# Macaron block on eight cores: seven matmuls without a reader removed, and one down projection issued later

### What is the reference?

```python
x = x + 0.5 * ffn(layernorm(x));  x = x + attn(layernorm(x));  x = x + 0.5 * ffn(layernorm(x))

def ffn(x):                                   # 16 experts of width 64, the best 2 per token, and a shared one
    scores = softmax(x @ Wg.T)
    cw = one_hot(top2(scores)) * scores       # weight of each expert, 0 for those not taken
    h = gated(einsum('td,edh->teh', x, W1))   # gated(y): u, g = halves of y; u * silu(g)
    return einsum('te,teh,ehd->td', cw, h, W2) + gated(x @ Ws1) @ Ws2

def attn(x):                                  # 16 heads of 8, causal, rotary q and k
    q, k, v = rotate(x @ Wq.T + bq), rotate(x @ Wv.T + bv), x @ Wk.T + bk
    return softmax(mask(q @ k.T / sqrt(128))) @ v @ Wo.T + bo
```

### Which lines change?

In the list of TensorE, the first half's down projection of unit 0 moves from behind `turned_mask` to behind `other_up(0, 4)`, the last up product of that half. The six calls of `fill`, seven matmuls of 128x128 by 128x512 in all, leave the attention. The other engines' lists stay as they are.

```diff
--- before.py
+++ after.py
@@ -561,13 +561,13 @@
             other_up(0, 2, bank=1)
             gate_up(0, 3, bank=0)
             turned_mask(bank=2)
-            ffn_down(0, 0, bank=3)
             features(1, bank=5)
             other_up(0, 3, bank=4)
             gate_up(0, 4, bank=2)
             logits(1, bank=0)
             weights_t(0, bank=6)
             other_up(0, 4, bank=7)
+            ffn_down(0, 0, bank=3)
             spread_weights(0, 1, bank=1)
             gate_up(1, 0, bank=2)
             spread_weights(0, 2, bank=6)
@@ -601,23 +601,18 @@
             ffn_down(1, 4)
             select(0, banks=(2, 0, 1, 4))
             values_in(0, bank=5)
-            fill(2, bank=3)
             max_scores(0, 0, 0, 0, bank=6)
             max_scores(0, 0, 1, 0, bank=2)
-            fill(1, bank=0)
             features(3, bank=5)
             max_scores(0, 1, 0, 0, bank=0)
             queries(1, bank=4)
             max_scores(0, 1, 1, 0, bank=6)
-            fill(1, bank=2)
             less_maximum(0, 0, bank=5)
-            fill(1, bank=0)
             max_scores(0, 2, 0, 0, bank=2)
             max_scores(0, 2, 1, 0, bank=0)
             scores(0, 0, 0, 0, bank=4)
             keys_in(1, bank=6)
             less_maximum(0, 1, bank=7)
-            fill(1, bank=4)
             scores(0, 0, 0, 1, bank=2)
             max_scores(0, 3, 0, 0, bank=4)
             scores(0, 1, 0, 0, bank=0)
```

### What does the profiler show before the change?

The page is one execution under the profiler, slowest core; times in us unless marked ns, Lnnn a source line. Parts: engine busy times, 40 slices in busy tenths (PEclk is TensorE's granted clock), DMA queues, the critical chain, the costliest instruction groups (busy, mean ns, idle before and its releaser), DMA issues.

```text
span 110.7 us, 3299 instructions; the slowest of 8 cores (107.1 to 110.7 us)
## 1 busy us (share of the span) xinstructions
PE 101.8 (92%) x1289; PEld 88.1 (80%) x1293; DVE 76.9 (69%) x206; ACT 64.9 (59%) x125; POOL 46.8 (42%) x92
## 2 busy tenths in 40 slices
PE   5988829999999989999999999999989999999991
PEld 5968719999999977677777786966568989999991
DVE  0379396393576668999999989996066477947452
ACT  5145934389176036189775767889957399960200
POOL 6653692068559702436344214137234255440000
PEclk9999995999999999999999999999999999999999
DMA  3899997200000000000000000000000000000101
GB/s 65 160 188 299 314 222 132 59 0 6 0 0 3 3 6 0 6 0 0 0 6 6 0 0 6 0 6 0 0 3 6 0 0 0 6 0 0 47 0 47
DMA packets 2558, 4.42 MB, mean 40 GB/s; under 512 B 368, under 2 KB 1520, under 8 KB 2416
## 3 DMA queue, kind: packets, MB, share of 16 engines
q1 hardware_dynamic: 2400, 4.16, 16.1%
q10 hardware_dynamic: 144, 0.07, 0.2%
HBM read 3.96 MB, written 0.26 MB: 38 GB/s over the span
## 4 chain that ended last, share of the span: by engine, by line
PE 60%; DVE 12%; ACT 9%; DMA 6%; issue 6%; POOL 2%; SPq 2%; DVEq 0%; ACTq 0%; POOLq 0%
PE ps L353 19%; PE ps L381 13%; DMA probs_b<-in_w_up 6%; PE ps L505 5%; PE ps L455 5%; PE ps L486 4%; DVE neg_max L1330 3%; PE ps L344 3%; ACT probs_b L1017 3%; PE ps L515 2%; DVE neg_max L1329 2%; PE ps L392 2%; PE ps L470 1%; PE ps L463 1%; POOL rstd L827 1%
## 5 line engine op out<-in xcount | busy, mean ns | idle before, releaser
L353 PE MATMUL ps<-xf_parts,up_parts 128*128 128x256 f32 x216 | 33.7, 298 | 1.3 <-ACT act L992 0.5
L353 PEld LDWEIGHTS ps<-xf_parts,up_parts 128*128 128x128 f32 x216 | 28.5, 195 | 2.2 <-ACT act L992 0.7
L381 PE MATMUL ps<-c_downs,hid 128*128 128x128 f32 x144 | 19.5, 281 | 2.1 <-issue 2.1
L381 PEld LDWEIGHTS ps<-c_downs,hid 128*128 128x128 f32 x144 | 18.0, 195 | 2.5 <-issue 2.3
L803 POOL TENSOR_TENSOR hid<-product,spread 128x512 f32<-128x512 f32 x10 | 12.7, 1283 | 11.5 <-ACT spread L984 9.8
L1332 DVE TENSOR_REDUCE neg_max<-ps 128x2 f32<-128x768 f32 (+1 forms) x16 | 16.4, 1083 | 0.5 <-PE ps L463 0.4
L1017 ACT ACTIVATE probs_b<-ps 128x1024 f32<-128x1024 f32 (+1 forms) x16 | 14.3, 946 | 3.0 <-PE ps L486 3.0
L992 ACT ACTIVATE act<-ps 128x512 f32<-128x512 f32 (+1 forms) x20 | 10.6, 560 | 6.3 <-PE ps L353 5.3
L1256 DVE TENSOR_TENSOR product<-ps,act 128x512 f32<-128x512 f32 x16 | 10.9, 687 | 3.7 <-PE ps L353 3.5
L455 PE MATMUL ps<-stacked 32*128 32x256 f32 (+1 forms) x96 | 11.3, 311 | 0.3 <-ACT probs_a L1017 0.3
L455 PEld LDWEIGHTS ps<-stacked 32*128 32x128 f32 x96 | 7.2, 183 | 3.1 <-issue 1.8
(11 more groups left out here) (118 smaller groups left out, 174.5 us busy)
## 6 DMA issues: line engine op xcount, KB each, us to landing
c_rows<-in_rows SPq DMA_DIRECT2D x1, 1026.0 KB, 16.1
probs_b<-in_w_up SPq DMA_DIRECT2D x4, 256.0 KB, 6.4
c_downs<-in_downs SPq DMA_DIRECT2D x1, 576.0 KB, 11.2
c_late<-in_late SPq DMA_DIRECT2D x1, 512.0 KB, 14.0
c_selectors<-in_selectors SPq DMA_DIRECT2D x1, 320.0 KB, 8.0
x_all<-in_x SPq DMA_DIRECT2D x2, 128.0 KB, 3.9
probs_b<-in_w_up SPq DMA_DIRECT2D x1, 128.0 KB, 3.3
out<-x_all SPq DMA_DIRECT2D x1, 128.0 KB, 1.9
```

The lines of the kernel that those rows point to most:

```text
L353: last = mm(bank[:, i * HALF:(i + 1) * HALF], up_parts[a][:, ch, side, :], xf_parts[n][:, b, :], start=(e == 0), stop=(e == len(UP_TERMS) ...
L381: last = mm(out_of(n, i), hid[:, k % HID_SLOTS, j * HALF + i * P:j * HALF + (i + 1) * P], c["w_down"][:, UNITS[u][j], :], start=first, sto ...
```

### How fast was the old version?

| what | value |
| --- | --- |
| time, median of 3 runs (lowest to highest) | 113.41 us (111.96 to 113.72) |
| the profiled execution: its time | 112.47 us |
| its span, slowest core (core 0) | 110.7 us |
| spans of cores 0 to 7 | 110.7, 107.8, 107.7, 107.9, 108.0, 110.5, 110.1, 107.1 us |
| mean granted TensorE clock of cores 0, 5, 6 / of the others | 0.985, 0.985, 0.984 / 1.000 |
| busy on core 0: TensorE, VectorE, ScalarE, GpSimd | 92%, 69%, 59%, 42% of the span |
| chain of waits that ended last: TensorE / VectorE / ScalarE | 60% / 12% / 9% of the span |

### What was expected?

TensorE's ordered list was taken as the bound; core 0 would end near 108.0 us, plus 1.77 us between span and time gives 109.8 us, put a little higher at 110.1 us; range 109.0 to 111.6 us.

### Faster or slower?

New time over old: 1.084, so slower.

The changed kernel takes 121.59 us (median of 4 runs, 121.29 to 121.65) against 112.77 us before (median of 4 runs), 8.82 us more. It is slower; 110.1 us had been forecast. In some executions, called slow, the cores of one die sit at a lower clock than the other's: ratios here are of fast executions alone (this one is 1.084, 95% interval 1.076 to 1.092), and medians go over all executions but one of the kernel with the move alone, which took 119.01 us with all four cores of a die at mean clocks of 0.829 to 0.867 and has no profile to show where they were low.

The account below looks back on a forecast made before the run.

Parts of the forecast that it names:

- Moving the first down projection frees TensorE from the wait for the down weights: First feed-forward block, core 0: first routing-weight spread near 18.7 us, 2.7 us sooner; end near 108.0 us.
- The seven matmuls cost 0.2 to 0.4 us: Taking out all seven fills, mostly where VectorE's maxima and the layer norm set the pace, gives 0.2 to 0.4 us.
- The clock holds in the attention without them: Attention: the clock stays full without fills, as from 56 to 82 us, where it stays at 1.00.
- The rival: Attention, 41 to 50 us: clock falls without the fills, 4 to 6 us more, about 115 us; chance of slower 0.06.

### Why was the prediction wrong?

The main cause: without the seven unread matmuls some core's TensorE falls to 1.2 GHz early in the attention and stays there, on the slowest cores of the profiled execution from 42 to 76 us. That costs such a core 11.8 us (119.4 against 107.6 us on a core that held the clock in the same execution), and the time is that of the slowest of eight cores. With the matmuls put back and the moved down projection left in its new place the kernel takes 110.24 us; with the matmuls taken out and the projection in its old place it takes 124.59 us; with both changes 121.59 us.

**Moving the first down projection frees TensorE from the wait for the down weights: right.** The first spread of routing weights was put near 18.7 us on core 0 (21.39 us before) and started at 18.58 us. The core was put at 108.0 us and, holding its clock, ended at 107.6 us. With the move alone the kernel took 110.24 us, 0.977 of before, where 110.1 us had been forecast for both changes. The move doesn't rule out an early fall: with it and three of the seven matmuls, one core was at 0.50 from 16 to 18 us, after a wait of 1.29 us for ScalarE.

**The seven matmuls cost 0.2 to 0.4 us: in line, as far as it went.** On cores that hold the clock the median span was 107.35 us without them (12 cores of two executions) and 107.6 us with them (24 cores of three): 0.25 us, where the spans within either group spread over 1.0 us and more. What was missed is what they gave in return.

**The clock holds in the attention without them: wrong, and this is the step that failed.** It was inferred from the stretch of 56 to 82 us, where the kernel before had no such matmul and kept 1.00; two stretches of its core 0:

```profile
56.00:60.00 4.00, 4.00 (x102) 3.00 (x100) 4.00 (x5) 2.55 (x5) 1.48 (x3) 1.00 0.00 0
65.00:70.00 5.00, 4.81 (x92) 3.52 (x91) 4.33 (x9) 3.40 (x7) 1.58 (x4) 1.00 0.02 3
```

But that stretch was entered at the full clock, with the matmuls issued just ahead of it (the last at 55.4 us), and it says nothing of the sparser work at 36 to 42 us. There the changed kernel's TensorE is busy for 5.15 of 6 us; with the matmuls in place it is busy for 5.51. Core 3 of each, changed kernel first, then the one with the move alone:

```profile
36.00:42.00 6.00, 5.15 (x97) 4.19 (x95) 4.90 (x15) 2.71 (x6) 0.80 (x2) 1.00 0.01 3
```

```profile
36.00:42.00 6.00, 5.51 (x100) 4.36 (x99) 4.65 (x14) 2.97 (x6) 0.80 (x2) 1.00 0.01 3
```

TensorE's waits on the changed kernel's core 3 in these 6 us (us in total, times, longest):

```profile
PE ps L432 <- DVE halves L1303: 0.5, 1, 0.5
PE ps L314 <- DVE xn L1181: 0.2, 1, 0.2
```

So the clock fell with no wait longer than 0.5 us before it. The Trainium skill's page "TensorE: Matmul & The Clock Gate" tells in its section "A second HAM failure mode: psum-queue depth-cycling" of a kernel in which TensorE "micro-idles between MM groups frequently enough that HAM oscillates" (HAM is its name for what sets TensorE's clock). This trace agrees that no long wait is needed; it differs in that the clock didn't oscillate but stayed at 0.50 for 34 us.

**The rival was named and mis-sized.** A fall in the attention without the matmuls was given 4 to 6 us, and a slower kernel a chance of 0.06, by the thought that it would last from 41 to 50 us and double the products there. It lasted 34 us. At the lower clock TensorE is busy throughout (15.96 of 16 us), so the attention no longer runs at VectorE's pace.

**One chance per core was overlooked.** About a third of the cores of the changed kernel fall for long (10 of 32), and the metric is the slowest of eight, so in all four runs it was the time of a fallen core. A profile of one core that held its clock would have shown a gain.

**What held the clock.** Not the width of the matmuls: with a stationary operand of 32 columns in place of 128 no core of 32 fell, and the time was 110.75 us. Not the pacing by their waits: with the calls and waits kept and nothing issued it was 121.56 us. Not just any of them: with only the first three, ahead of the second half's queries at 41 us, the kernel took 110.3 us, and with only the last four 127.93 us. That matmuls must be issued there is shown; whether it is their streaming or the delay that they give to the steps behind them is not. What the clock's monitor counts isn't known from this, and neither is what ends the fall.

### What carries over to other kernels?

Matmuls that nobody reads may be what keeps TensorE's clock up: before taking them out, look at the granted clock where they stand and ask whether the work around them is sparse, and take out a few at a time, as here the last four could go for a short fall and the first three could not. A stretch that keeps the full clock once entered at it is no evidence for another stretch ahead of it. With a metric of the slowest core, look at the clock of every core over several executions: a mishap that hits one core in three hits nearly every run.

### What did the runs show of the hardware?

All eight cores of the changed kernel's profiled execution were busy alike ahead of the fall (TensorE 5.14 to 5.16 of 6 us from 36 to 42 us), and cores 0 and 7 were within 0.1 us of each other in their steps; core 7 fell and core 0 did not. So whether a core falls isn't decided by its program alone. The section "What's actually happening" of the Trainium skill's page "TensorE: Matmul & The Clock Gate" says that the activity window runs freely and isn't reset when a kernel starts; no run here shows that window, but cores that differ at equal work fit it.

The place and length of a fall varied widely for the same program: core 5 of that execution was low only between 49 and 53 us and ended at 109.0 us with a mean clock of 0.984, cores 3 and 7 were low from 42 to 76 us and ended near 119.5 us with 0.857. And once down, a TensorE busy for 16.00 of 16 us (core 3, 60 to 76 us) did not bring the clock back at once. No single piece of work was seen to end a fall: on core 3 the clock came back just behind sixteen products of `probs_b` and `v_aug` that ended at 75.75 us; with only the last four matmuls kept, the same sixteen on core 1 ended at 77.96 us, and the clock stayed at 0.50 until 90 us.
